# A spilled spectrum laid out block by block in DRAM, and its spills ordered ahead of the tile loads

### What does this kernel compute?

```python
x = normal(4, 512, 128, 128)                      # b, c, h, w, float32
Z = rfft2(x, norm="ortho")                        # 128 x 65 modes
hr, hi = gelu(complex_linear(Z, w1, b1))          # 8 channel blocks of 64
yr, yi = softshrink(complex_linear(h, w2, b2), 0.01)
Z = where(first 64 x 33 modes, y, Z)
y = irfft2(Z, s=(128, 128), norm="ortho")
return x + einsum("oc,bchw->bohw", fuse_w, y)     # fuse_w 512 x 512
```

### Which lines change?

The spill tensor's shape goes from (rows, modes, 512 channels) to (4 blocks, rows, modes, 128 channels). A partition of a spill, 8 modes of 128 channels, is then one run of 4 KB and not eight of 512 bytes; a row of a mode is read back in four runs of 512 bytes, one per block, and not in one of 2 KB, and each load of et is one DMA per block, so the semaphore counts change. The loads of tiles 0 and 1 are issued after block three's spills and those of tiles 2 and 3 after the first loads of et; before, all four stood ahead of the spills of the third block's third and fourth job.

```diff
@@ -128,8 +128,8 @@
     ACT = mybir.ActivationFunctionType
 
 
-    spill_store = spill.rearrange("h (r m) c -> (h r) m c", r=2)
-    spill_load = spill.rearrange("h m c -> m h c")
+    spill_store = spill.rearrange("k h (r m) c -> k (h r) m c", r=2)
+    spill_load = spill.rearrange("k h m c -> k m h c")
 
     with ExitStack() as ctx:
         def sb(name, shape, dt=fp32):
@@ -246,6 +246,9 @@
             for s in range(blocks * I1_JOBS - EB, blocks * I1_JOBS):
                 spilled_modes(eng, s)
 
+        def et_loads(m):
+            return 1 + m // ETB * CB if m % ETB < 2 else (m // ETB + 1) * CB
+
         def tile_in(eng, m):
 
             eng.wait_ge(x_in[m % XB], (CB * X_CHUNKS // XB + m // XB + 1) * 16)
@@ -264,8 +267,11 @@
                 for part, (E, ready) in enumerate(((E_hi, "e_act"), (E_lo, "e_dve"))):
                     sp.wait_ge(evac[ready], s + 1)
                     m, p0, p1 = part * KN + 2 * I1_KW * j, 2 * rows.start, 2 * rows.stop
-                    sp.dma_start(spill_store[p0:p1, m:m + 2 * I1_KW, cb * P:(cb + 1) * P],
-                                 E[p0:p1, s % EB, :, :].bitcast(fp32)).then_inc(done, 16)
+                    sp.dma_start(spill_store[cb, p0:p1, m:m + 2 * I1_KW, :].rearrange("p m c -> p (m c)"),
+                                 E[p0:p1, s % EB, :, :].bitcast(fp32).rearrange("p m c -> p (m c)")).then_inc(done, 16)
+
+            def load_modes(m, k, done):
+                sp.dma_start(et[m % ETB][:, :, k * P:(k + 1) * P].bitcast(fp32), spill_load[k, :, m * TH:(m + 1) * TH, :]).then_inc(done, 16)
 
             def load_chunk(q):
                 sp.dma_start(xbuf[:, q % XB, :], xw[q, :, :]).then_inc(x_in[q % XB], 16)
@@ -286,15 +292,18 @@
                         sp.dma_start(fuse_raw[:, :, :], fuse_t.rearrange("(k c) o -> c k o", c=P)).then_inc(fuse_in, 16)
                 elif stage == "i1" and cb < FIRST:
                     spill_modes(cb, j, range(HO), spilled[j % EB])
-                if (stage, j, cb) == ("s1", S1_JOBS - 1, CB - 1):
-                    sp.wait_ge(job_done, DONE[stage, j, cb])
-                    for m in range(XB):
-                        load_tile(m)
+
+            sp.wait_ge(job_done, DONE["s1", S1_JOBS - 1, CB - 1])
+            for m in range(2):
+                load_tile(m)
 
             sp.wait_ge(job_done, DONE["s2", S2_JOBS - 1, CB - 2])
             spilled_blocks(sp, FIRST)
             for m in range(2):
-                sp.dma_start(et[m][:, :, 0:FIRST * P].bitcast(fp32), spill_load[:, m * TH:(m + 1) * TH, 0:FIRST * P]).then_inc(et_first_in[m], 16)
+                for k in range(FIRST):
+                    load_modes(m, k, et_first_in[m])
+            for m in range(2, XB):
+                load_tile(m)
 
             head, tail = range(2 * TH), range(2 * TH, HO)
             for j in range(I1_JOBS):
@@ -306,7 +315,7 @@
             spilled_modes(sp, CB * I1_JOBS - EB - 2)
             sp.wait_ge(head_spilled, EB * SPILLS)
             for m in range(2):
-                sp.dma_start(et[m][:, :, FIRST * P:C].bitcast(fp32), spill_load[:, m * TH:(m + 1) * TH, FIRST * P:C]).then_inc(et_in[m], 16)
+                load_modes(m, FIRST, et_in[m])
             for j in range(I1_JOBS - EB, I1_JOBS):
                 spill_modes(CB - 1, j, tail, spilled[j % EB])
             spilled_blocks(sp, CB)
@@ -322,7 +331,8 @@
                     sp.wait_ge(job_done, DONE["i2", TURN[0, CB - 1], CB - 1])
                 elif m > ETB:
                     sp.wait_ge(i2_done, TURN[m - ETB, CB - 1] + 1 - len(AHEAD))
-                sp.dma_start(et[m % ETB][:, :, :].bitcast(fp32), spill_load[:, m * TH:(m + 1) * TH, :]).then_inc(et_in[m % ETB], 16)
+                for k in range(CB):
+                    load_modes(m, k, et_in[m % ETB])
                 if m >= XB:
                     store(m - XB, 0, CB)
                     load_tile(m)
@@ -350,9 +360,9 @@
                 if turn == 0:
                     pe.wait_ge(g_ready, 1)
                 if m < 2 and k < FIRST:
-                    pe.wait_ge(et_first_in[m], 16)
+                    pe.wait_ge(et_first_in[m], FIRST * 16)
                 else:
-                    pe.wait_ge(et_in[m % ETB], (m // ETB + 1) * 16)
+                    pe.wait_ge(et_in[m % ETB], et_loads(m) * 16)
                 if turn >= len(AHEAD) + 2:
                     pe.wait_ge(u_ready, turn - 1)
                 for h in range(TH):
@@ -760,7 +770,7 @@
     nc = bacc.Bacc("TRN2", target_bir_lowering=False, num_devices=CORES)
     aps = [nc.dram_tensor(n, a.shape, mybir.dt.float32, kind="ExternalInput").ap() for n, a in in_maps[0].items()]
     out = nc.dram_tensor("out", (TILES, P, CB * TP), mybir.dt.float32, kind="ExternalOutput").ap()
-    spill = nc.dram_tensor("spill", (HO, 4 * KN, C), mybir.dt.float32, kind="Internal").ap()
+    spill = nc.dram_tensor("spill", (CB, HO, 4 * KN, P), mybir.dt.float32, kind="Internal").ap()
     spectral_mix(nc, *aps, out, spill)
     r = run_bass_kernel_spmd(nc, in_maps, core_ids=list(range(CORES)))
     halves = [r.results[core]["out"].reshape(TILES, P, CB, TP).transpose(2, 1, 0, 3).reshape(C, HO, W) for core in range(CORES)]
```

### What did one profiled run look like?

One profiled execution on the slowest core, in us unless ns is written; L12 is line 12 of the kernel. 1 busy time (PEld: TensorE's weight loads), 2 busy tenths in 40 slices (PEclk: granted clock), 3 DMA queues, 4 the chain that ended last, 5 costly groups with the idle time before them and its releaser, 6 DMA issues.

```text
span 527.1 us, 10112 instructions; the slowest of 8 cores (518.8 to 527.1 us)
## 1 busy us (share of the span) xinstructions
PE 451.7 (86%) x4088; PEld 384.2 (73%) x4088; DVE 339.6 (64%) x642; ACT 209.0 (40%) x392; POOL 142.7 (27%) x125
## 2 busy tenths in 40 slices
PE   3579998789998699999065775999999999999997
PEld 3569986589876697779065354888888888888885
DVE  0225699256984488865369764677777777777762
ACT  1225788137882569855167421112221111111110
POOL 3002332022320214203113022233334444443330
PEclk9999999979999799999688898899999999999999
DMA  8995488993759955099710766877777767775123
GB/s 249 333 339 168 126 227 235 233 215 115 226 163 214 220 154 180 19 213 311 165 54 0 160 157 178 269 241 244 242 250 239 253 244 242 243 247 186 80 90 150
DMA packets 53949, 103.78 MB, mean 197 GB/s; under 512 B 2320, under 2 KB 37136, under 8 KB 45968
## 3 DMA queue, kind: packets, MB, share of 16 engines
q1 hardware_dynamic: 53456, 102.08, 65.3%
q0 software_dynamic: 448, 1.06, 0.8%
HBM read 69.58 MB, written 33.55 MB: 196 GB/s over the span
## 4 chain that ended last, share of the span: by engine, by line
PE 65%; DMA 16%; DVE 7%; ACT 5%; SPq 4%; issue 2%; ACTq 0%; DVEq 0%
PE ps L365 11%; PE ps L366 11%; PE ps L367 11%; DMA spill<-E_lo 9%; PE ps L390 8%; PE ps L359 5%; DMA xbuf<-xw 5%; PE ps L401 4%; PE ps L403 4%; PE ps L415 3%; PE ps L451 3%; SPq L267 3%; DMA et<-spill 3%; PE ps L417 2%; PE ps L416 2%
## 5 line engine op out<-in xcount | busy, mean ns | idle before, releaser
L365 PE MATMUL ps<-u_hi,fuse_hi 128*128 128x512 f32 x256 | 101.8, 398 | 1.8 <-POOL u_lo L713 1.0
L366 PE MATMUL ps<-u_lo,fuse_hi 128*128 128x512 f32 x256 | 101.4, 396 | 0.0
L367 PE MATMUL ps<-u_hi,fuse_lo 128*128 128x512 f32 x256 | 101.3, 396 | 0.0
L390 PE MATMUL ps<-cst,xbuf 128*64 128x66 f32 x2048 | 74.4, 228 | 24.6 <-DMA xbuf<-xw 15.9
L390 PEld LDWEIGHTS ps<-cst,xbuf 128*64 128x64 f32 x2048 | 67.0, 141 | 36.3 <-issue 19.8
L700 POOL TENSOR_TENSOR z_lo<-modes,z_hi 128x704 fp32r<-128x704 f32 x24 | 40.5, 1686 | 167.2 <-DVE z_hi L590 167.2
L713 POOL TENSOR_TENSOR u_lo<-fuse_raw,u_hi 128x512 fp32r<-128x512 f32 x32 | 41.9, 1310 | 85.0 <-ACT u_hi L487 85.0
L401 PE MATMUL ps<-cst,Bw 128*128 128x128 f32 x264 | 54.4, 290 | 10.2 <-DVE E_lo L621 10.2
L580 DVE SCALAR_TENSOR_TENSOR fuse_raw<-ps,e,xbuf 128x128 f32<-128x128 f32 x128 | 36.0, 344 | 38.5 <-PE ps L359 38.4
L713 POOL TENSOR_TENSOR u_lo<-modes,u_hi 128x512 fp32r<-128x512 f32 x32 | 41.2, 1288 | 67.3 <-ACT u_hi L487 67.3
L359 PE MATMUL ps<-g_parts,et 128*128 128x256 f32 x256 | 41.6, 287 | 20.6 <-DMA et<-spill 20.6
(11 more groups left out here) (63 smaller groups left out, 678.4 us busy)
## 6 DMA issues: line engine op xcount, KB each, us to landing
xbuf<-xw SPq DMA_DIRECT2D x31, 1024.0 KB, 7.8
xbuf<-xp SPq DMA_DIRECT2D x16, 1024.0 KB, 9.1
et<-spill SPq DMA_DIRECT2D x14, 1024.0 KB, 6.0
out<-ot_even SPq DMA_DIRECT2D x8, 1024.0 KB, 5.1
spill<-E_hi SPq DMA_DIRECT2D x14, 512.0 KB, 7.9
spill<-E_lo SPq DMA_DIRECT2D x14, 512.0 KB, 8.6
out<-modes SPq DMA_DIRECT2D x7, 1024.0 KB, 5.2
et<-spill SPq DMA_DIRECT2D x2, 768.0 KB, 7.5
```

The costliest lines, as they stand in the source:

```text
L365: mm(mix_out(o), w_hi, u_hi[m % 2][:, k, :], start=(k == 0), stop=False)
L366: mm(mix_out(o), w_hi, u_lo[m % 2][:, k, :], start=False, stop=False)
L367: return mm(mix_out(o), w_lo, u_hi[m % 2][:, k, :], start=False, stop=(k == CB - 1))
L390: last = mm(bank(n, i // 4)[h0:h0 + H // 2, (i % 4) * SN:(i % 4 + 1) * SN], xc[:, q % XB, c0 + i, h0:h0 + H // 2], f_w, start=True, stop=True)
```

### What were the times without the change?

| | |
|---|---|
| time, median of 3 runs | 526.52 us (526.2 to 529.52) |
| the profiled execution, time / span of its slowest core | 528.94 us / 527.1 us |
| TensorE / VectorE / ScalarE / GpSimd busy | 86% / 64% / 40% / 27% |
| DMA | 103.78 MB in 53949 packets, mean 197 GB/s |
| fullest slice of the span (third of 40, chunk loads only) | DMA share 9 tenths, 339 GB/s |
| SyncE: the four tile loads issued | at 229.21 us |
| SyncE: third block, the last four spill issues | at 232.50, 233.76, 244.06 and 249.02 us |
| SyncE: first et loads issued | at 257.94 us |

### What did the forecast say?

The prediction took the DMA path to the spill tensor and back as the bound where the change acts. Gains of 9 + 10 + 2 = 21 us, less 1 us margin, off 526.5 gave 506 us, range 499 to 515.

### Faster or slower?

Run time went down by 3.5%.

The kernel after takes 508.95 us (median of 4 runs, 507.41 to 511.94), the kernel before in the same session 528.02 us (median of 4). The ratio is 0.9645 with a 95% interval of 0.958 to 0.971: 2.9% to 4.2% faster.

What follows compares the result with a forecast made beforehand.

Steps and rivals of the forecast that it cites:

- one term, 10 us: Third block: spills land near 243 us, not 257.9, et near 254, not 264.8; about 10 us off the 13.2 us wait.
- the 16 us stretch: Blocks one and two, spills beside chunk loads: 5.4 us saved at 339 GB/s, about 4.5 us each, 9 us together.
- Forecast 2 us: Last block: tail spills shrink from 10 to about 7 us, tile 2's read in 512 byte runs is not faster.
- the 8.13 us that the forecast named: Before the inverse stage: given as TensorE's wait for tile 2, part of 20.6 us idle for et.
- a DMA share of about 0.8: Steady state: shorter reads add about 1.5 us per 13 us tile, share rises from 0.67 and hides behind TensorE.
- the way to a slower kernel that the prediction named: Steady state: 512 byte reads cost three times as much, et loads bound it, about 560 us; slower by over 1% 0.04.
- the margin of 1 us: Whole kernel: 1 us taken off the summed gain of 21 us before subtracting from 526.5 us.

### Why was the prediction right, and where it was off?

**Main cause.** The kernel became 19.1 us faster (528.02 to 508.95 us) mostly because the spills are written in 4 KB runs. In one session, beside 524.07 us of the kernel before, the kernel with this layout alone and the old order took 509.86 us; with the new layout and order, but a gap that cuts the writes into 512 byte runs again, it took 519.88 us; with the new order alone, spills left in 512 byte runs, 516.91 us (all but 509.86 us are single timings). So the layout alone is worth some 14 us and the order alone some 7 us, but on top of the layout the order adds 0.9 and 3.3 us by the medians of two sessions, with ranges that overlap. That it is the length of the runs rests on the kernel with the gap, which also doubles the distance between rows in DRAM.

**The two parts overlap.** Both shorten one queue: tile loads, late spills and et loads, which TensorE waits for before its first i2 (the transform over w). From the third block's first spill issue to that matmul it takes 40.9 us before, 34.1 us with the order alone, 33.9 and 34.5 us with the layout alone, 30.8 us with both. The prediction gave this stretch one term, 10 us, on the step that the spills no longer queue behind 4 MB of tile loads. It put the landing of the spills near 243 us and of et near 254 us, which is 20.7 and 31.7 us after a first spill issue at 222.3 us. The mean core showed 10.1 us, with et loads starting 20.3 us and i2 30.8 us after that issue; TensorE's wait there fell from 13.18 us (core 0) to 1.94 us (core 7). So the size was right, and the mechanism in part: the order alone brought 6.8 of the 10.1 us, the layout alone, with the tile loads still in front, 6.4 to 7.0 us.

**Blocks one and two: mechanism right, size off.** The forecast was 9 us, on the step that "at 339 instead of 224 GB/s, the 16 us stretch needs 10.6 us". The traces show 7.0 us between the two executions, and 3.4 to 9.6 us from any execution that spills in 512 byte runs to any that spills in 4 KB. The shortest period of a block on any core is 60.5 us, so 12.3 us were to be had in the mean core and 5.3 us of them were left. The rate that this step took did not come: from 3 to 15 us after a block's first spill issue the mean core moved 227 and 219 GB/s in blocks one and two before, and 269 and 296 GB/s after, not 339. The windows of core 7 after, and core 4 after, from first to last spill issue of block one (last three columns granted clock, DMA share, GB/s), show how far cores differ:

```profile
88.47:107.63 19.16, 14.87 (x160) 11.09 (x160) 10.61 (x15) 7.74 (x14) 2.88 (x5) 1.00 0.85 253
```

```profile
86.89:101.75 14.86, 13.80 (x152) 10.23 (x153) 10.60 (x15) 6.86 (x12) 2.87 (x5) 1.00 0.86 288
```

On core 4 TensorE waits 0.41 us at most at a time there; core 7 takes the 19 us that it took before. The DMA share, 0.85 and 0.86, does not tell them apart. What was missing in the step is that 224 GB/s is not the rate of 512 byte runs as such, nor 339 that of 4 KB runs: both depend on what seven other cores do. With one core alone, the same windows of blocks one and two moved at 279 and 309 GB/s with 512 byte runs and at 339 and 343 GB/s with 4 KB runs, so the forecast's rate came where the neighbours were idle.

The two effects more than add up. Blocks one and two together took 121.7 us with long runs on one core; short runs alone add 0.8 us to that (one core, kernel before), company alone 4.6 us (eight cores, kernel after), and both together 11.6 us (eight cores, kernel before). The whole change is worth 7.7 us to a core alone (498.23 to 490.54 us) and 19.1 us to the eight.

The Trainium skill, HBM Reference, section Specifications (TRN2), says that two neighbouring cores share the bandwidth of one HBM domain, about 358 GB/s each when both stream. The traces agree that neighbours go together: in a later execution of the kernel after, the second period was 61.0 and 60.5, 60.5 and 60.6, 65.4 and 64.8, 60.5 and 60.5 us for the four pairs, and over five executions (before, after twice, the layout alone twice) the periods of neighbours differ by 1.0 us in the mean, those of other cores by 2.2 us. They do not show that figure as the limit here, as the mean core moved 219 to 296 GB/s in the windows above. What the cores share that slows them is not shown, as no run had only one pair at work.

**The last block: sum right, terms off.** Forecast 2 us: tail spills down from 10 us to about 7, and a read of tile 2 in 512 byte runs that is not faster. The stretch to the load of tile 2 fell by 1.5 us, from 26.9 to 25.4 us. From the first tail spill's issue to that load it went from 10.2 to 9.1 us only, and tile 2's load, now in 512 byte runs, left its own stretch at 6.8 us (7.0 before), where the forecast had it eat up about a microsecond. A smaller gain and a smaller loss than forecast gave nearly the same sum, which is in part luck. TensorE's wait for tile 2 was 6.10 us before and 4.80 us after on the two slowest cores; the 8.13 us that the forecast named for it are the time from the load's issue to the end of the wait, of which TensorE idles only the last part.

**Steady state: right in what counts.** The forecast expected 1.5 us more transfer in each 13 us tile and a DMA share of about 0.8, hidden behind TensorE. TensorE is indeed busy 52.00 of 52 us, and the mean share of the eight cores did not rise, 0.76 before and after. On one core alone it rose from 0.68 to 0.73, about 0.7 us of transfer a tile, so the shorter reads may have a price, but it is small and costs no time here. The first et loads agree: from their issue to the first i2 it takes 5.8 us before and, with 512 byte reads and the old order, 5.4 and 5.9 us. So the way to a slower kernel that the prediction named, a 512 byte read at three times the price, did not come. Its 560 us do not follow from its own terms either: 14 us in the place of 13 us adds some 16 us over 16 tiles, and 14 us with 2 MB of x and out on top, about 6 us at 339 GB/s, would add over 100 us.

**Small terms not forecast** add up to 0.9 us: 1.0 us lost before block one, where the program is the same, 1.0 us won from the first i2 to the fourth block's spills, 0.9 us in the last stage. The forecast gain, 20 us with its margin, stands beside 19.1 us in the medians: 2 us of blocks one and two are missing, and the margin of 1 us and the small terms cover most of it. The forecast time of 506 us is 3 us low, half of which is that it started from 526.5 us and the kernel before took 528.02 us beside the kernel after.

### What carries over to other kernels?

When a tensor is written once and read once, give the long runs to the side whose landing somebody waits for: here the writes free the two buffers and gate the first read, while the short reads hide behind a busy TensorE. Before adding up the gains of two edits, ask whether both shorten the same queue in front of the same wait; here some 7 us and some 14 us made 17 to 19 us. And a DMA rate read from a stretch in which all cores transfer is the rate of that crowd: one run on a single core tells how much of it is the shape of the transfer. The gain has to be timed on all cores, though: a core alone gained 7.7 us, the eight 19.1 us.

### What did the runs show of the hardware?

Spills written in 512 byte runs beside chunk loads moved 219 and 227 GB/s a core with eight cores at it and 279 and 309 GB/s on one core alone, at a mean DMA share of 1.00 to 1.01 each time: a full share says that packets are under way, not that the engines are at their rate. With 4 KB runs it was 269 and 296 GB/s (share 0.93 and 0.95) and, alone, 339 and 343 GB/s (share 0.99). From one execution to the next the rate of the mean core varies: over all executions on eight cores it was 219 to 259 GB/s with 512 byte runs and 269 to 304 GB/s with 4 KB runs. The Trainium skill, DMA: Bandwidth & Descriptors, section Specifications, puts the smallest transfer at line rate at 512 bytes. For the reads the traces nearly agree: in steady state the mean share stayed at 0.76 on eight cores and rose from 0.68 to 0.73 on one. For the writes they don't, as 512 byte runs fell short of 4 KB runs on one core (279 against 339, 309 against 343 GB/s) and more so on eight, and here the measurement decides.

A DMA issue was held on SyncE when many runs met a long queue: 9.4 to 10.8 us on every core for a spill of 1024 runs issued behind four tile loads (4 MB), at most 2.5 us for such spills of the same block without tile loads in front, and at most 0.65 us for spills of 128 runs behind the same four loads. The wait was the issuer's, and everything behind it in the program waited too.

Eight cores with the same program are not equally fast: within one execution of the kernel after, spans ran from 492.1 to 510.1 us, and the period of a block from 60.5 to 65.7 us. The metric takes the slowest.
